# GpSimd clears a small buffer behind each late scatter and early gather, and gathers by the tile instead of in fours

## The chip, the cores and the metric

One core of a Trainium2 chip. The metric is device time in microseconds; a change is judged by the ratio of the new kernel's time to the old one's. The program runs in one launch.

## The reference

Sixteen graphs of 512 tokens with 128 features (8192 tokens in all). First a graph attention layer, then a routed mixture of 16 experts, two per token:

```python
x = x + gnn(layernorm(x), adj, W, a_1, a_2, a_12, W_1, W_2)   # attention over each graph's edges, elu
z = layernorm(x)
topk_vals, topk_idx = top_k(z @ gate_w + gate_b, 2)            # of 16 experts
topk_w = softmax(topk_vals)
h = relu(einsum('bsh,ehf->bsef', z, w1) + b1)                  # f = 256
moe = sum(topk_w * (h @ w2 + b2)[chosen])
y = z + moe
x = x + (y - mean(y)) / sqrt(var(y) + eps) * gamma + beta
```

Only the two chosen experts of a token are needed, and the kernel computes only these.

## The kernel before

The program has two stages that overlap at their seam. In the graph stage a loop over graphs (`turns(body)`) runs attention for graph k, and the router for graph k-3. In the expert stage a loop over `NT` = 158 tiles of 128 token rows, each tile of one expert, runs two matrix products. The tiles come in two sets: tiles 0 to 94 hold the tokens of graphs 0 to 9, tiles 95 to 157 those of graphs 10 to 15.

Tokens get to their tiles through HBM. The router writes for every token and each of its two experts a row number (`slots`). `scatter_row(g, i, j)` on GpSimd then sends 128 rows (part i of graph g, choice j) into the bins with one indirect DMA at L587: 8 scatters a graph, 128 in all. SyncE's queue loads the bins tile by tile into `xg` (four tiles a load, at most 28 tiles ahead). TensorE transposes a batch of four tiles (L1010), multiplies with the first weights (L1023, 16 matmuls a batch; VectorE has copied each tile's weights to `w1_cur` at L1355), ScalarE applies bias and relu (L789), and TensorE multiplies with the second weights (L1036 adds the bias, L1038, 16 matmuls a batch). VectorE finishes a tile at L1386: it scales the product, adds the token row, writes `y` and raises `s_y`. SyncE's queue stores `y` to the results in HBM (L528).

`gather_results(g)` on GpSimd brings a graph's results back to token order: 8 indirect DMAs (L640) into one of six `yy` buffers. Its order is fixed: graph 0 to 15, behind all scatters on the same engine. Each gather waits until enough tiles are finished. `last_tile(g)` is the last tile that can hold a row of graph g: 22 for graph 0, eight more for each further graph up to 94 for graph 9, then 117 for graph 10, up to 157 for graph 15. On top of it a pacing rule asks for five more tiles for every four gathers (`BURST` = 4):

```python
def tiles_for_gather(g, n):
    paced = last_tile(0) + 1 + (g * TPG * K + n) // BURST * (BURST + 1)
    return min(max(last_tile(g) + 1, paced), NT)
```

When a graph's eight gathers have landed, VectorE adds the two choices, takes statistics, normalises and adds the result to `x_sb`; ScalarE supplies a root in between, and SyncE's queue stores the graph (L509). Where this sits in VectorE's tile loop is written out by hand: `STATS[g]` is the tile after which the sum and statistics of graph g begin (tile 46 + 10g before), `CENTRE` one tile later, `FINAL` five, ScalarE's `ROOT` seven, and SyncE's `STORE` 28. Graphs whose tile number lies past the last tile are done behind the loop, one after another; the last graph is done in two halves (`last_part`).

GpSimd also makes the row statistics for the graph stage (`rstds`, L573 and L578), among the scatters.

Of the kernel before, what the change touches and what calls it, by code (L numbers as in the profile page):

```python
# [6 lines left out]
BF16 = mybir.dt.bfloat16  # L7
# [6 lines left out]
P = 128  # L14
# [5 lines left out]
def graph_attention_and_routed_experts(nc, x, adj, W, a_1, a_2, a_12, W_1, W_2, gate_w, gate_b, w1, b1, w2, b2,  # L20
                                       gamma, beta, out):
    G, N, D = x.shape
    TPG = N // P
    TILES = G * TPG
    TOK = G * N
    E, _, F = w1.shape
    FC = F // P
    K = 2
# [14 lines left out]
    NT = sum(REAL)  # L43
# [13 lines left out]
    RB = 4  # L57
    PARTS = 3
    LAST_PARTS = ((0, 2), (2, 4))
    BURST = 4  # L60

    bins = [nc.dram_tensor(f"expert_bins_{u}", (sum(PLACES[:u + 1]) * P, ROW), F32, kind="Internal").ap()
            for u in range(2)]
# [4 lines left out]
    with ExitStack() as ctx:  # L68
        def sb(name, shape, dt=F32):
            return ctx.enter_context(nc.sbuf_tensor(name, shape, dt))  # L70

        def sem(name):
            return ctx.enter_context(nc.semaphore(name))
# [61 lines left out]
        mv = sb("mv", [P, 2 * TPG, 2])  # L135
        var_eps = sb("var_eps", [P, 2 * TPG])
        rstd = sb("rstd", [P, 2 * TPG])
        feat_shift = sb("feat_shift", [P, TPG])
        row_out = sb("row_out", [P, RB, K, TPG, ROW])
        slots = sb("slots", [P, G, TPG, K], U32)  # L140
# [74 lines left out]
        s_mm2, s_y = sem("expert_out_done"), sem("expert_out_made")  # L215
        s_st = [sem(f"results_stored_{u}") for u in range(SG)]
        s_place = sem("places_made")
        s_gap, s_gtanh = sem("gap_made"), sem("gate_tanh_made")
        s_yy = [sem(f"results_loaded_{u}") for u in range(YB)]
        s_fvar = sem("final_var_made")  # L220
# [10 lines left out]
        def wait_for(eng, s, value):  # L231

            if not isinstance(value, int) or value > 0:
                eng.wait_ge(s, value)
# [79 lines left out]
        def pos(t):  # L314

            return t if t < REAL[0] else t - REAL[0] + PLACES[0]

        STATS = {g: 46 + 10 * g for g in range(G - 2)}
        CENTRE = {g: n + 1 for g, n in STATS.items()}
        FINAL = {g: n + 5 for g, n in STATS.items()}  # L320
        ROOT = {g: n + 7 for g, n in STATS.items()}
        STORE = {g: n + 28 for g, n in STATS.items()}

# [14 lines left out]
        def last_tile(g):  # L338

            u = 0 if g < GROUPS[0][1] else 1  # L340
            return min(8 * (g - GROUPS[u][0] + 1) + E - 1, REAL[u]) - 1 + REAL[0] * u

        def tiles_for_gather(g, n):

            paced = last_tile(0) + 1 + (g * TPG * K + n) // BURST * (BURST + 1)
            return min(max(last_tile(g) + 1, paced), NT)

        def last_group(g):

            return group_of(last_tile(g))  # L350

        def chunks_used(u, g):

            def upto(n):
                return -(-min(8 * n + E - 1, REAL[u]) // CH) if n else 0

            n = g - GROUPS[u][0]
            return range(upto(n), upto(n + 1))
# [32 lines left out]
        def stored(eng, q):  # L391

            done = [t for t in range(NT) if stored_as(t) and group_of(t) <= q and group_of(t) % SG == q % SG]
            eng.wait_ge(s_st[q % SG], 16 * len(done))
# [152 lines left out]
        def _(pool):  # L547
# [33 lines left out]
            def scatter_row(g, i, j):  # L581
                r = g % RB
                u = 0 if g < GROUPS[0][1] else 1
                if i == 0 and j == 0:
                    for c in chunks_used(u, g):
                        pool.wait_ge(s_blank_bins[u][c], 16)
                nc.gpsimd.indirect_dma_start(bins[u], bass.IndirectOffsetOnAxis(ap=slots[:, g, i, j:j + 1], axis=0),  # L587
                                             row_out[:, r, j, i, :], None).then_inc(s_bin[r], 16)

            def after_masked(k, i):  # L590
                if has(k, 0):
                    pool.wait_ge(s_em, k * TPG + i + 1)
# [37 lines left out]
            def gather_results(g):  # L630
                b, q = g % YB, last_group(g)
                for old in range(last_group(g - 1) + 1 if g else 0, q + 1):
                    stored(pool, old)
                wait_for(pool, s_sum, g - YB + 1)
                rows = (pos(max(t for t in range(NT) if group_of(t) == q)) + 1) * P
                for i in range(TPG):
                    for j in range(K):
                        pool.wait_ge(s_y, tiles_for_gather(g, i * K + j))
                        done = s_yy_late if g == G - 1 and i >= LAST_PARTS[1][0] else s_yy[b]
                        nc.gpsimd.indirect_dma_start(yy[:, b, i, j * D:(j + 1) * D], None, results[0:rows, :],  # L640
                                                     bass.IndirectOffsetOnAxis(ap=slots[:, g, i, j:j + 1],
                                                                               axis=0)).then_inc(done, 16)
            pool.wait_ge(s_blank_results, 16)
            for g in range(G):
                gather_results(g)
# [437 lines left out]
        def _(dve):  # L1083
# [372 lines left out]
            for t in range(NT):  # L1456
# [15 lines left out]
                if 18 <= t < 18 + 2 * G and t % 2:  # L1472
                    add_beta((t - 18) // 2)
                if graph_at(t, STATS) is not None:
                    final_stats(graph_at(t, STATS))
                    final_variance(graph_at(t, STATS))
# [90 lines left out]
```

## Time and profile before

| | us |
|---|---|
| median of 3 runs | 585.7 (581.51 to 585.93) |
| the profiled execution | 584.36, its span 582.6 |
| last y (L1386) ends | 542.77 |
| last gather's instruction ends | 569.87 |

| engine | busy us | share of span |
|---|---|---|
| TensorE, matmuls | 461.4 | 79% |
| TensorE, weight loads | 389.4 | 67% |
| VectorE | 392.1 | 67% |
| ScalarE | 320.0 | 55% |
| GpSimd | 322.5 | 55% |

The profile names engines PE (TensorE matmuls), PEld (its weight loads), DVE (VectorE), ACT (ScalarE), POOL (GpSimd) and SP (SyncE). A row of a timeline gives the start, the duration, the engine, the line, the operation, what it writes and reads, how many are merged, and in brackets the idle time before it and what ended that. "remote" means that the trace does not show the releaser, "issue" that it shows no wait at all. The granted clock is a share of TensorE's full 2.4 GHz; its lower level is 0.5.

### The profile page before, as it was taken

How to read it: one execution, taken by the hardware profiler on the slowest of the kernel's cores; microseconds unless marked ns; L12 is line 12 of the kernel's file. 1: busy time of each engine (PE TensorE's matmuls, PEld its weight loads, DVE VectorE, ACT ScalarE, POOL GpSimd, SP SyncE). 2: the span in 40 equal slices, each digit the busy share in tenths (PEclk: the TensorE clock that was granted, in tenths of full speed). 3: DMA queues.
4: the chain of work that ended last, by engine and by line, in shares of the span. 5: the costliest groups of instructions: out<-in, count | busy, mean ns of one | idle time of the engine just before them, and what ended most of it. 6: DMA issues, size and time to landing. Idle time of an engine off the chain costs nothing.

```text
span 582.6 us, 11571 instructions
## 1 busy us (share of the span) xinstructions
PE 461.4 (79%) x3193; PEld 389.4 (67%) x3215; DVE 392.1 (67%) x1805; ACT 320.0 (55%) x860; POOL 322.5 (55%) x336
## 2 busy tenths in 40 slices
PE   6899998988989898887935969888969889896000
PEld 5477766676767666667935959788968779695000
DVE  5457988877988889677932726657663936564945
ACT  3888887777778877674613614434534345343000
POOL 3203476665776666556671574647673635565771
PEclk9999999998999999998985978979988969698555
DMA  7646747526664452811221535455554635443421
GB/s 222 220 144 213 239 150 210 184 94 197 198 187 137 116 159 65 267 41 39 55 87 51 133 86 129 115 132 155 155 146 124 160 89 146 108 118 100 125 69 50
DMA packets 82275, 78.84 MB, mean 135 GB/s; under 512 B 7795, under 2 KB 67619, under 8 KB 80934
## 3 DMA queue, kind: packets, MB, share of 16 engines
q1 hardware_dynamic: 73446, 60.99, 36.5%
q0 software_dynamic: 8192, 16.86, 10.3%
q8 instruction: 28, 0.46, 0.4%
q14 instruction: 33, 0.27, 0.2%
q10 hardware_dynamic: 576, 0.26, 0.2%
HBM read 44.44 MB, written 33.65 MB: 134 GB/s over the span
## 4 chain that ended last, share of the span: by engine, by line
PE 36%; DVE 26%; another core or an unknown queue 11%; issue 11%; ACT 11%; POOL 2%; DMA 1%; DVEq 1%; ACTq 1%; POOLq 0%; SPq 0%
PE bank L1023 8%; PE bank L1038 8%; PE bank L872 4%; PE bank L882 3%; PE bank L912 3%; PE bank L890 3%; DVE y L1386 3%; DVE no_edge L1093 2%; POOL yy L640 2%; PE bank L929 2%; ACT relu L677 2%; DVE row_out L1157 2%; PE bank L1010 2%; DVE w_cur L1355 2%
## 5 line engine op out<-in xcount | busy, mean ns | idle before, releaser
L640 POOL DMA_INDIRECT yy<-expert_results,slots x128 | 135.8, 1061 | 96.7 <-DVE y L1386 63.5
L587 POOL DMA_INDIRECT expert_bins<-row_out,slots x128 | 138.3, 1081 | 59.6 <-issue 39.8
L789 ACT ACTIVATE hidT<-bank,b_cols 128x128 f32<-128x128 f32 x316 | 88.7, 388 | 116.0 <-remote 78.9
L1038 PE MATMUL bank<-w_sb,hidT 128*128 x632 | 107.1, 305 | 16.6 <-issue 16.2
L1386 DVE SCALAR_TENSOR_TENSOR y<-bank,xg 128x128 f32<-128x128 f32 x158 | 47.3, 345 | 98.9 <-remote 81.3
L1038 PEld LDWEIGHTS bank<-w_sb,hidT 128*128 128x128 f32 x632 | 91.9, 205 | 21.7 <-issue 18.9
L1023 PE MATMUL bank<-xgT,w_cur 128*128 128x128 f32 x632 | 94.8, 303 | 11.6 <-issue 11.0
L1023 PEld LDWEIGHTS bank<-xgT,w_cur 128*128 128x128 f32 x632 | 87.0, 215 | 17.0 <-issue 16.7
L890 PEld LDWEIGHTS bank<-vh,probT 128*128 128x128 f32 x512 | 63.9, 193 | 16.1 <-issue 14.2
L882 PE MATMUL bank<-featT,qT 128*128 128x512 f32 x128 | 66.2, 599 | 4.9 <-DVE no_edge L1093 2.8
L890 PE MATMUL bank<-vh,probT 128*128 128x128 f32 x512 | 66.0, 277 | 1.2 <-ACT probT L672 1.2
L1115 DVE CUSTOM_DVE_ANT_0 prob<-bank,relu 128x512 f32<-128x512 f32 x64 | 43.3, 683 | 23.4 <-ACT relu L677 23.4
L681 ACT ACTIVATE prob<-prob,row_min 128x512 f32<-128x512 f32 x64 | 46.2, 722 | 22.1 <-DVE row_min L1115 20.6
L573 POOL TENSOR_SCALAR var_eps<-mv 128x4 f32<-128x4 f32 x32 | 8.7, 272 | 87.5 <-DVE mv L1104 87.2
L672 ACT COPY probT<-bank 128x512 f32<-128x512 f32 x64 | 36.3, 586 | 26.3 <-PE bank L872 15.7
L677 ACT ACTIVATE relu<-bank 128x512 f32<-128x512 f32 x64 | 37.7, 591 | 4.4 <-PE bank L882 4.1
L578 POOL TENSOR_TENSOR rstd<-var_eps,half 128x4 f32<-128x4 f32 x32 | 38.2, 1193 | 2.7
L1036 PE MATMUL bank<-b_sum,ones_bf 96*128 x158 | 36.2, 229 | 3.9 <-issue 3.2
L1355 DVE COPY w_cur<-w_all 128x256 f32 x158 | 35.9, 290 | 2.1 <-PE bank L1023 1.4
L872 PEld LDWEIGHTS bank<-ident,prob 128*128 128x128 f32 x256 | 30.4, 145 | 9.1 <-issue 6.1
L872 PE MATMUL bank<-ident,prob 128*128 128x128 f32 x256 | 36.4, 274 | 0.1
L797 ACT ACTIVATE final_root<-final_var 128x4 f32<-128x4 f32 x15 | 3.3, 218 | 50.7 <-DVE final_var L1407 46.5
(153 smaller groups left out, 765.2 us busy)
## 6 DMA issues: line engine op xcount, KB each, us to landing
adj_sb<-in_adj_dram SPq DMA_DIRECT2D x16, 1024.0 KB
expert_bins<-xg SPq DMA_DIRECT2D x10, 1032.0 KB, 8.5
expert_results<-y SPq DMA_DIRECT2D x78, 128.0 KB
xg<-expert_bins SPq DMA_DIRECT2D x38, 258.0 KB
x_sb<-in_x_dram SPq DMA_DIRECT2D x16, 256.0 KB
out_dram<-x_sb SPq DMA_DIRECT2D x15, 256.0 KB
expert_bins<-row_out,slots POOLq DMA_INDIRECT x128
w_all<-in_L_ffn_w_dram SPq DMA_DIRECT2D x1, 2048.0 KB, 13.8
```

Of the source, the lines that this page charges most:

```text
L587: nc.gpsimd.indirect_dma_start(bins[u], bass.IndirectOffsetOnAxis(ap=slots[:, g, i, j:j + 1], axis=0), row_out[:, r, j, i, :], None).then_ ...
L640: nc.gpsimd.indirect_dma_start(yy[:, b, i, j * D:(j + 1) * D], None, results[0:rows, :], bass.IndirectOffsetOnAxis(ap=slots[:, g, i, j:j + 1],
L677: nc.scalar.activation(relu4[:, i % 2, :], bank[i % 2][:, :], ACT.Relu, scale=4.0).then_inc(s_relu, 1)
L681: nc.scalar.activation(prob[:, i, :], prob[:, i, :], ACT.Exp, bias=row_min[:, i:i + 1], scale=-1.0, accum_out=tile_at(row_sum, k, i)).then ...
L789: r = nc.scalar.activation(hidT[:, t % NB, c * P:(c + 1) * P], hidden_of(t, c), ACT.Relu, bias=b1_cols[:, bass.ds(e * FC + c, 1)])
L872: last = nc.tensor.transpose(bank[2 + i % 2][:, c * P:(c + 1) * P], prob[:, i, c * P:(c + 1) * P], ident[:, :])
L882: mm(bank[i % 2][:, :], qT[:, b, i * P:(i + 1) * P], featT[:, b, :], start=False, stop=True).then_inc(s_s, 1)
L890: last = mm(bank[6][:, i * P:(i + 1) * P], probT[:, i, c * P:(c + 1) * P], vh[:, b, c, 0:D], start=(c == 0), stop=(c == TPG - 1))
L1023: m1 = mm(hidden_of(t, c), w1_cur[:, t % WS, c * P:(c + 1) * P], xgT[:, t % NB, :], start=True, stop=True)
L1038: m2 = mm(out_psum(t), hidT[:, t % NB, c * P:(c + 1) * P], w2_sb[:, bass.ds((e * FC + c) * D, D)], start=False, stop=(c == FC - 1))
L1355: V.tensor_copy(w1_cur[:, t % WS, :], w1_all[:, bass.ds(e, 1), :].rearrange("p a f -> p (a f)")).then_inc(s_w1, 1)
L1386: V.scalar_tensor_tensor(out=y[:, y_slot(t), :], in0=out_psum(t), scalar=xg[:, v, D:D + 1], in1=xg[:, v, 0:D], op0=ALU.mult, op1=ALU.add). ...
```

## The change

GpSimd gets a buffer of 280 columns of bf16 (`idle`) and a function `pause` that clears it. The pause stands behind every scatter of graphs 12 to 15 (32 of them) and every gather of graphs 0 to 10 (88). Each clearing waits for the one before it. The rule of fours goes: gather n of graph g now waits for tile `last_tile(g) + 1 + n`. And the tile after which graph g's statistics begin moves from 46 + 10g to 48 + 12g, which moves `CENTRE`, `FINAL`, `ROOT` and `STORE` with it.

```diff
-    BURST = 4
+    PAUSE_BEHIND, PAUSE, PAUSED = (0, 1), 280, 11
...
+        idle_sb = sb("idle", [P, PAUSE], BF16)
...
+        s_pause = sem("pauses_over")
...
-        STATS = {g: 46 + 10 * g for g in range(G - 2)}
+        STATS = {g: 48 + 12 * g for g in range(G - 2)}
...
-        def tiles_for_gather(g, n):
-
-            paced = last_tile(0) + 1 + (g * TPG * K + n) // BURST * (BURST + 1)
-            return min(max(last_tile(g) + 1, paced), NT)
...
                 nc.gpsimd.indirect_dma_start(bins[u], bass.IndirectOffsetOnAxis(ap=slots[:, g, i, j:j + 1], axis=0),
                                              row_out[:, r, j, i, :], None).then_inc(s_bin[r], 16)
+                if g >= G - 4:
+                    pause(j)
+
+            pauses = [0]
+
+            def pause(j):
+
+                if j in PAUSE_BEHIND:
+                    wait_for(pool, s_pause, pauses[0])
+                    nc.gpsimd.memset(idle_sb[:, :], 0.0).then_inc(s_pause, 1)
+                    pauses[0] += 1
...
-                        pool.wait_ge(s_y, tiles_for_gather(g, i * K + j))
+                        pool.wait_ge(s_y, min(last_tile(g) + 1 + i * K + j, NT))
...
+                        if g < PAUSED:
+                            pause(j)
```

## Rows read from the trace of the kernel before

**Rows 1.** The page: busy us, share of the span, instructions.
```profile
PE 461.4 (79%) x3193; PEld 389.4 (67%) x3215; DVE 392.1 (67%) x1805; ACT 320.0 (55%) x860; POOL 322.5 (55%) x336
```

**Rows 2.** Waits: engine, line, releaser: us in total, times, longest.
```profile
DVE y L1386 <- remote: 81.3, 19, 13.5
```

**Rows 3.** Windows: length, then busy (count) of PE, PEld, DVE, ACT, POOL; clock.
```profile
405.50:421.60 16.10, 14.96 (x131) 14.47 (x132) 11.48 (x53) 8.51 (x30) 9.18 (x9) 1.00 0.61 158
421.60:429.00 7.40, 7.40 (x69) 7.32 (x68) 6.96 (x30) 4.96 (x18) 5.95 (x5) 1.00 0.66 180
429.00:438.00 9.00, 4.10 (x16) 2.66 (x15) 3.77 (x19) 1.15 (x4) 7.03 (x7) 0.68 0.47 114
438.00:445.60 7.60, 7.19 (x46) 7.06 (x47) 4.66 (x20) 4.53 (x16) 0.00 (x1) 0.71 0.30 79
...
463.50:470.90 7.40, 3.17 (x10) 2.02 (x10) 2.22 (x10) 1.15 (x4) 5.81 (x6) 0.69 0.40 110
```

**Rows 4.** Windows of L1023 alone: length, PE busy (count), PEld busy (count), clock.
```profile
290.00:320.00 30.00, 6.04 (x32) 5.47 (x32) 0.72 0.27 77
320.00:530.00 210.00, 81.48 (x552) 74.48 (x552) 0.89 0.50 129
```

**Rows 5.** Timeline of PE: first and last of four undisturbed batches of L1023.
```profile
321.20 1.95 PE L1023 MATMUL bank<-xgT,w_cur 128*128 128x128 f32 x16
...
334.57 2.02 PE L1023 MATMUL bank<-xgT,w_cur 128*128 128x128 f32 x16
```

**Rows 6.** Timeline of all engines from 426 to 428.5.
```profile
426.15 1.44 POOL L640 DMA_INDIRECT yy<-expert_results,slots  x1 [0.30 <-issue]
...
426.58 0.89 DVE L1355 COPY w_cur<-w_all 128x256 f32 x4
...
427.78 0.87 DVE L1386 SCALAR_TENSOR_TENSOR y<-bank,xg 128x128 f32<-128x128 f32 x3 [0.30 <-remote]
```

**Rows 7.** Timeline of POOL in the graph stage: scatter, variance instruction, scatter.
```profile
103.92 0.96 POOL L587 DMA_INDIRECT expert_bins<-row_out,slots  x1 [0.31 <-issue]
104.91 0.25 POOL L573 TENSOR_SCALAR var_eps<-mv 128x4 f32<-128x4 f32 x1
...
106.48 1.12 POOL L587 DMA_INDIRECT expert_bins<-row_out,slots  x1 [0.20 <-issue]
```

**Rows 8.** POOL's instructions by line: busy us, mean ns | idle before.
```profile
L640 POOL DMA_INDIRECT yy<-expert_results,slots x128 | 135.8, 1061 | 96.7 <-DVE y L1386 63.5 <-issue 33.2
...
L600 POOL MEMSET b_sum<- 96x2048 bf16 x1 | 1.8, 1802 | 0.0
...
L549 POOL MEMSET before_bf<- 128x128 bf16 x1 | 0.2, 203 | 0.0
```

**Rows 9.** Timeline of POOL: late scatters, and the first and last of 24 gathers.
```profile
286.27 0.42 POOL L573 TENSOR_SCALAR var_eps<-mv 128x4 f32<-128x4 f32 x1 [1.82 <-DVE mv L1104]
...
288.02 1.10 POOL L587 DMA_INDIRECT expert_bins<-row_out,slots  x1 [0.20 <-issue]
...
325.79 0.96 POOL L587 DMA_INDIRECT expert_bins<-row_out,slots  x1 [16.89 <-DVE slots L1326]
...
539.95 0.94 POOL L640 DMA_INDIRECT yy<-expert_results,slots  x1 [5.82 <-DVE y L1386]
...
568.92 0.95 POOL L640 DMA_INDIRECT yy<-expert_results,slots  x1 [0.30 <-issue]
```

**Rows 10.** Timeline of DVE in the tail: the sums' beginnings, last y, last halves.
```profile
540.31 0.68 DVE L1392 TENSOR_TENSOR acc<-yy 128x512 f32<-128x512 f32 x1
...
542.43 0.34 DVE L1386 SCALAR_TENSOR_TENSOR y<-bank,xg 128x128 f32<-128x128 f32 x1
...
545.59 0.68 DVE L1392 TENSOR_TENSOR acc<-yy 128x512 f32<-128x512 f32 x1
...
573.89 0.43 DVE L1494 TENSOR_TENSOR acc<-yy 128x256 f32<-128x256 f32 x1 [0.98 <-DVE x_sb L1423]
...
579.70 0.61 DVE L1528 SCALAR_TENSOR_TENSOR x_sb<-acc,final_rstd,x_sb 128x128 f32<-128x128 f32 x2
```

## The prediction

> **What bounds the kernel now.** Read the busy shares first: no engine is full, TensorE has 79% of the span [rows 1]. So the waits come next. VectorE, which finishes every expert tile at L1386, stood idle 81.3 us in 19 waits of up to 13.5 us whose releaser the trace lost (the view's word is "remote") [rows 2]. It was short of TensorE's results. Third, the windows over single stretches of the expert stage tell why [rows 3]. From 405.5 to 421.6 GpSimd gathers in fours with rests between, and TensorE issues 131 matmuls in 16.1 us. At 421.6 twelve gathers start back to back. For 7.4 us TensorE keeps its pace (69 matmuls); from 429 to 438 it does 16 in 9.0 us. When GpSimd rests (438 to 445.6) TensorE recovers, at a granted clock of 0.71 on the mean, so at half clock (1.2 GHz) for part of it. The same happens at 463.5 to 470.9: 10 matmuls in 7.4 us, GpSimd busy 5.81. So a run of transfers with only 0.30 us between them is what TensorE's stalls go with, and a rest ends them.
>
> How much that costs: undisturbed, a batch of four tiles (16 matmuls of L1023) takes (334.57 - 321.20)/3 = 4.46 us [rows 5]. From 320 to 530 the chip did 552 of them, 34.5 batches, worth 154 us in 210: 56 us lost [rows 4]. From 290 to 320, under sixteen scatters back to back, 2 batches in 30 us: 21 us lost. Together 77 us. Part of the 21 is graph work that shares TensorE; I leave it in and take less than all of it below.
>
> After the last tile (last y ends 542.77) there are 39.8 us of tail, in which 24 gathers are still owed, one every 1.25 us from 539.95 to 569.87 [rows 9, 10].
>
> **The change, part by part.**
>
> *One transfer with its pause.* A gather takes 1061 ns on the mean and 0.94 to 0.95 us undisturbed; the next follows 0.30 us later [rows 8, 9]: 1.36 us on the mean. No row has a memset behind a transfer. The nearest is the variance instruction behind a scatter: 103.92 + 0.96 = 104.88, it starts at 104.91, a gap of 0.03; and a transfer behind a computation starts after 0.20 [rows 7]. The memset itself, 280 columns: 128 columns of bf16 take 203 ns, 2048 columns on 96 partitions 1802 ns [rows 8]; on the line between them, 0.83 ns a column, 280 come to 0.33 us. Its own semaphore was set a transfer earlier, so the wait is taken at nothing; it would cost up to the 0.30 us between two transfers. Period: 1.061 + 0.03 + 0.33 + 0.20 = 1.62 us. Ends: 0.95 + 0.03 + 0.20 + 0.20 = 1.38 with the small memset, and 1.06 + 0.30 + 1.80 + 0.30 = 3.46 with the large one; 280 lies near the small one, so I keep 1.62 and treat 1.8 and more as a rival.
>
> VectorE's copies of weights stretch transfers: the gather of 426.15 took 1.44 us while four copies of L1355 ran [rows 6]. The Trainium skill has the rule behind it (SBUF — State Buffer, Who interferes with whom): a VectorE copy in a two-port mode and GpSimd hold a shared port pair one at a time. By it the memset is stretched as well, and a copy may wait for a memset, at most 0.33 us; the mean of 1061 against 947 already has that stretch in it, so the sum stays.
>
> *What the pause gives TensorE.* Non-transfer time per period goes from 0.30 us to 0.03 + 0.33 + 0.20 = 0.56. Does that suffice? With 0.30 the stall builds up. The nearest row on the other side is that stretched gather: 1.44 - 0.95 = 0.49 us more, so 0.79 us in which GpSimd made no headway; it ended at 427.59 and the y that VectorE lacked was released at 427.78 [rows 6]. Between "no relief" at 0.30 and "relief" at 0.79, 0.56 lies 53% of the way. I take 53% of 77 us: 41 us. Both ends stay: nothing, and all 77.
>
> *The gathers no longer paced in fours.* Before, gather n waited for tile 23 + 5(n // 4); now the first ten groups wait for one tile more per gather. GpSimd, at 1.62 us, is slower than a relieved TensorE (1.11 us a tile), so it runs without a rest from the first paused scatter. Its chain: 16 scatters from 288.02 (group 15's slots come later, after 16.89 us of idling [rows 9], but sooner by its share of the 21 us lost, about 11 of them, so at some 315): 288 + 16 x 1.62 = 314, then 8 scatters to 328, 88 paused gathers x 1.62 = 143 to 471, 40 unpaused x 1.36 = 54 to 525. From the last gather's end to the span's end: 582.6 - 569.87 = 12.7. This chain ends at about 538.
>
> *The last 40 without pause.* They start at about 471 with tiles still to do, back to back, so the old stalls return: two like those of [rows 3], 9.0 - 4.1 and 7.4 - 3.2, about 8 us with the slow clock behind them cut short.
>
> *Statistics moved from tile 46 + 10g to 48 + 12g.* In the loop this is the same work later, hidden under the same matmuls, and it needs its gathers landed: 12 tiles take 13.4 us relieved, eight paused gathers 13.0, so the slack of the first group lasts; it is gone once the period passes 1.67. But only groups 0 to 9 now begin inside the loop, where 0 to 11 did. So groups 10 to 14 lie behind the last y: VectorE from last y to the next group's sum 545.59 - 542.77 = 2.8 (finishing group 9), then 5 x (545.59 - 540.31) = 26.4, the two last halves 573.89 to 580.31 = 6.4, to the end 2.3 [rows 10]: 38 us, against 39.8 before. Here the tail stops being GpSimd's and becomes VectorE's.
>
> *At nothing:* the pauses of group 12's scatters delay the row statistics queued behind them on GpSimd by 3 x 0.26 us, against an idle 1.82 in front of them [rows 9]; without that cover the delay reaches VectorE's rows. SP's stores of finished groups move along with their sums; two more of them follow the loop, behind VectorE's work. The ring of six gather buffers is freed by the statistics, group 6 by those of tile 48, long past by then.
>
> **The sum.** Last y: 542.8 - 41 + 8 = 510. VectorE's tail: 510 + 38 = 548. GpSimd's chain: 538, earlier. Span 548, plus 1.8 around it (584.4 - 582.6), 549.8 us. The profiled execution is 1.3 us under the median of the runs, well within their spread. Forecast: 550 us, 6% faster.
>
> **Rivals.**
>
> 1. *GpSimd becomes the bound.* Chain 288 + 112p + 54 + 12.7. At p = 1.8 it ends at 556, at 1.95 at 573; from p = 2.03 on nothing is won. For it: the large memset row and the stretching copies. Against: 280 columns lie near 128. Time 564 to 579, taking in a relief of only a quarter (542.8 - 19 + 8 + 38 = 570).
>
> 2. *TensorE's stalls have another cause.* Then last y stays at 542.8 and only the tail changes: 542.8 + 38 + 1.8 = 583 us, no difference. For it: the matmuls need no result of those gathers. Against: the stalls end within about 2 us of GpSimd's rest, each time. The Trainium skill speaks for this rival (SBUF — State Buffer, Who interferes with whom): PE and ACT never wait on anyone. By that the pause would buy nothing; the windows disagree as far as they go.
>
> 3. *The opening is too short and the fours are missed* (the other side). Place: tiles 23 to 103, where GpSimd is now never made to rest. Price: 56 us lost beside the 104 gathers ahead of the last y is 0.54 us each; now 120 lie ahead of it, 16 more: 9 us. Last y 551, end 551 + 38 + 1.8 = 591 us, and more if a run without rest keeps TensorE at the 10 matmuls in 7.4 us for longer. It decides from a last y later than 544.6 on. For it: rests of more than 1 us, which the fours gave, are the only ones that the windows show to work for sure.
>
> **Chances.** Relief by a third or more, 530 to 563 us: 0.60, and 550 the likeliest, its own range 535 to 563. Rival 1: 0.13. Rival 2: 0.12. Rival 3: 0.15. A measurement of this kernel tells about 1% from no change; faster by more than that: 0.60 + 0.13 = 0.73; within it (579.8 to 591.6): rival 2 and the low edge of rival 3, 0.14; slower: 0.13. For the range: below 530 (all 77 us back and a shorter period) 0.04, above 592 about 0.13, so 530 to 592; more than 0.6 of it is on the faster side.
>
> **What would show it.** A transfer and its memset every 1.5 to 1.7 us, memset about 330 ns. TensorE's windows between 340 and 470 near 40 matmuls per 4.46 us, granted clock near 1.0 there; the idle of L1386 with a lost releaser well under 81 us. Stalls again after the last paused gather. First gather at 325 to 340, last near 525. Behind the last y about 38 us with VectorE busy, five full groups of 5.3 us. The forecast is wrong if the matmul rate in paused stretches is still near 16 in 9 us (rival 3), if rates and stalls don't change (rival 2), or if the period is 1.8 us or longer (rival 1).

## The result and the profile after

The changed kernel took 573.4 us (median of 10 runs, 566.1 to 582.7) where the kernel before took 585.8 (median of 10) on the same chip: a ratio of 0.982, 95% interval 0.974 to 0.989. That ratio leaves out each kernel's slower executions; the medians alone give 0.979. It is faster by 1.8% (1.1 to 2.6%); the forecast was 6%. The sign was right, and 23 of the 36 us are missing.

The profiled execution took 580.6 us (span 578.8), above the median; a second profile of the same kernel, with a span of 570.3, stands beside it below. First the page's busy line, to set against [rows 1]:

```profile
PE 462.5 (80%) x3193; PEld 388.9 (67%) x3215; DVE 401.9 (69%) x1805; ACT 319.0 (55%) x860; POOL 356.4 (62%) x456
```

GpSimd has 120 instructions and 34 us more, the memsets. Then its instructions by line (count | busy, mean ns | idle before) and a stretch of its timeline, to set against [rows 8, 9]:

```profile
L584 POOL DMA_INDIRECT expert_bins<-row_out,slots x128 | 136.0, 1062 | 39.8 <-issue 34.0 <-DVE slots L1336 4.4 <-DVE row_min L1125 1.4
L648 POOL DMA_INDIRECT yy<-expert_results,slots x128 | 129.5, 1012 | 63.2 <-issue 38.3 <-DMA expert_results<-y 12.6 <-DVE y L1396 12.3
L595 POOL MEMSET idle<- 128x280 bf16 x120 | 42.4, 353 | 0.1
```

```profile
318.36 0.96 POOL L584 DMA_INDIRECT expert_bins<-row_out,slots  x1 [2.31 <-DVE slots L1336]
...
333.61 1.71 POOL L648 DMA_INDIRECT yy<-expert_results,slots  x1 [3.19 <-DMA expert_results<-y]
335.32 0.34 POOL L595 MEMSET idle<- 128x280 bf16 x1
335.82 0.96 POOL L648 DMA_INDIRECT yy<-expert_results,slots  x1 [0.16 <-issue]
336.77 0.36 POOL L595 MEMSET idle<- 128x280 bf16 x1
337.29 0.95 POOL L648 DMA_INDIRECT yy<-expert_results,slots  x1 [0.16 <-issue]
...
553.11 0.94 POOL L648 DMA_INDIRECT yy<-expert_results,slots  x1 [0.30 <-issue]
```

The pause does what it says. The memset takes 353 ns, starts at once behind the transfer, and the next transfer starts 0.16 us behind it: 337.29 - 335.82 = 1.47 us undisturbed. The first gather starts at 333.6, as forecast.

The windows of TensorE's first product (L1033, L1023 before), to set against [rows 4], and two windows of all engines:

```profile
290.00:320.00 30.00, 8.35 (x62) 0.89 0.40 107
320.00:530.00 210.00, 80.42 (x530) 0.90 0.49 127
...
420.00:440.00 20.00, 17.39 (x81) 15.83 (x82) 7.48 (x31) 7.29 (x24) 15.06 (x24) 0.60 0.42 107
470.00:480.00 10.00, 10.00 (x93) 9.90 (x91) 9.52 (x44) 6.57 (x24) 0.00 (x0) 1.00 0.56 147
```

Behind the paused scatters TensorE does 62 matmuls of its first product in 30 us, where it did 32 (41 to 43 in three later traces without these pauses). But from 320 to 530 it does 530, where it did 552: nothing is won there. Where GpSimd happens to rest (470 to 480) TensorE does 93 matmuls in 10 us; from 420 to 440, with a paused gather every 1.5 us for most of it, 81 in 20 us, at a granted clock of 0.60. VectorE's waits for y say the same, against the 81.3 us of [rows 2]:

```profile
DVE y L1396 <- remote: 77.1, 18, 8.0
```

The end of the loop and the groups behind it, on VectorE, to set against [rows 10]:

```profile
539.64 0.68 DVE L1402 TENSOR_TENSOR acc<-yy 128x512 f32<-128x512 f32 x1
541.75 0.34 DVE L1396 SCALAR_TENSOR_TENSOR y<-bank,xg 128x128 f32<-128x128 f32 x1
544.91 0.68 DVE L1402 TENSOR_TENSOR acc<-yy 128x512 f32<-128x512 f32 x1
549.93 0.68 DVE L1402 TENSOR_TENSOR acc<-yy 128x512 f32<-128x512 f32 x1
```

The last y ends at 542.1, where it ended at 542.8 (forecast 510). The tail, from there to the span's end, is 36.7 us (forecast 38), VectorE busy with one group each 5.0 to 5.3 us. In the second profile the last y ends at 533.1 and the tail is 37.2 us.

### The profile page after: what moved, and what is told of

Read it like the earlier page. It is cut to its first block, busy times and chain, and to the rows that moved or that the text cites. A ratio compares the mean times of both kernels' runs of the same rounds, so it can differ in the third digit from the quotient of the medians.

```text
span 578.8 us, 11691 instructions
## 1 busy us (share of the span) xinstructions
PE 462.5 (80%) x3193; PEld 388.9 (67%) x3215; DVE 401.9 (69%) x1805; ACT 319.0 (55%) x860; POOL 356.4 (62%) x456
## 3 DMA queue, kind: packets, MB, share of 16 engines
q0 software_dynamic: 8192, 16.86, 10.6%
## 4 chain that ended last, share of the span: by engine, by line
PE 36%; DVE 36%; issue 11%; another core or an unknown queue 8%; ACT 6%; DVEq 1%; ACTq 1%; DMA 1%; POOL 0%; SPq 0%; POOLq 0%
PE bank L1033 11%; PE bank L1048 10%; DVE prob L1125 3%; DVE bn L1109 2%; PE bank L892 2%; DVE no_edge L1103 2%; DVE y L1396 2%; PE bank L1020 2%; PE bank L882 2%; PE bank L900 2%; DVE row_out L1167 2%; DVE w_cur L1365 2%; DVE acc L1424 2%; DVE z L1138 2%
## 5 line engine op out<-in xcount | busy, mean ns | idle before, releaser
L648 POOL DMA_INDIRECT yy<-expert_results,slots x128 | 129.5, 1012 | 63.2 <-issue 38.3
L584 POOL DMA_INDIRECT expert_bins<-row_out,slots x128 | 136.0, 1062 | 39.8 <-issue 34.0
L799 ACT ACTIVATE hidT<-bank,b_cols 128x128 f32<-128x128 f32 x316 | 87.4, 379 | 105.5 <-remote 75.9
L1033 PE MATMUL bank<-xgT,w_cur 128*128 128x128 f32 x632 | 95.5, 302 | 13.3 <-issue 10.0
L1033 PEld LDWEIGHTS bank<-xgT,w_cur 128*128 128x128 f32 x632 | 86.7, 212 | 19.3 <-issue 19.0
L900 PEld LDWEIGHTS bank<-vh,probT 128*128 128x128 f32 x512 | 63.9, 193 | 15.6 <-issue 14.2
L1125 DVE CUSTOM_DVE_ANT_0 prob<-bank,relu 128x512 f32<-128x512 f32 x64 | 43.0, 682 | 20.6 <-ACT relu L687 20.5
L1365 DVE COPY w_cur<-w_all 128x256 f32 x158 | 45.0, 346 | 1.7 <-issue 1.6
L575 POOL TENSOR_TENSOR rstd<-var_eps,half 128x4 f32<-128x4 f32 x32 | 41.0, 1282 | 2.7
L595 POOL MEMSET idle<- 128x280 bf16 x120 | 42.4, 353 | 0.1
```

Source lines behind the costliest of these rows:

```text
L595: nc.gpsimd.memset(idle_sb[:, :], 0.0).then_inc(s_pause, 1)
L799: r = nc.scalar.activation(hidT[:, t % NB, c * P:(c + 1) * P], hidden_of(t, c), ACT.Relu, bias=b1_cols[:, bass.ds(e * FC + c, 1)])
L900: last = mm(bank[6][:, i * P:(i + 1) * P], probT[:, i, c * P:(c + 1) * P], vh[:, b, c, 0:D], start=(c == 0), stop=(c == TPG - 1))
L1033: m1 = mm(hidden_of(t, c), w1_cur[:, t % WS, c * P:(c + 1) * P], xgT[:, t % NB, :], start=True, stop=True)
L1125: V.tensor_tensor_reduce(prob[:, i, :], bank[i % 2][:, :], relu4[:, i % 2, :], -ALPHA, 3e38, ALU.add, ALU.min, row_min[:, i:i + 1]).then_i ...
L1365: V.tensor_copy(w1_cur[:, t % WS, :], w1_all[:, bass.ds(e, 1), :].rearrange("p a f -> p (a f)")).then_inc(s_w1, 1)
```

## The experiments

Each group below ran on one chip, with the kernel before on the same chip. The median of the kernel before was 585.2, 585.1, 568.3, 565.8 and 583.4 us on the five, so times of different groups are compared by their ratios only, and ends of y between groups with care. A ratio with an interval is formed as that of the result; "by medians" is the quotient of the two medians. The four columns on the right come from one profiled execution a kernel, up to 7.2 us off the kernel's median, and 12.8 us under it for "dense, old tiles again". "Tiles 23 to 103" is the time between the ends of those tiles' y in the trace; "tail" is from the last y's end to the span's end. Tile 23 ends before any gather of that trace starts, between 326 and 340 us in groups 1 and 2, so what lies ahead of it in a "last y" is not the gathers'. "Dense" stands for gathers by the tile, "old tiles" for statistics from tile 46 + 10g.

| kernel | median us | ratio to before | tiles 23 to 103 | 103 to 157 | last y | tail |
|---|---|---|---|---|---|---|
| before (first profile) | | | 127.4 | 83.2 | 542.8 | 39.8 |
| changed (first profile) | 573.4 | 0.982 (0.974 to 0.989) | 132.1 | 80.3 | 542.1 | 36.7 |
| 1 changed again | 574.8 | 0.991 (0.985 to 0.996) | 128.5 | 75.5 | 533.1 | 37.2 |
| 1 pauses alone | 557.2 | 0.958 (0.948 to 0.967) | 116.0 | 76.8 | 522.3 | 38.2 |
| 1 no pauses | 592.3 | 1.006 (0.995 to 1.017) | 137.0 | 80.1 | 556.9 | 39.6 |
| 1 gathers last | 694.1 | | 91.7 | 56.8 | 481.0 | 211.4 |
| 2 plain gathers | 516.7 | | 92.3 | 56.3 | 488.2 | 26.7 |
| 2 fours, new statistics tiles | 570.9 | 0.976 by medians | 113.2 | 75.6 | 519.1 | 49.7 |
| 2 longer pause | 568.6 | 0.972 by medians | 107.9 | 85.1 | 519.8 | 50.9 |
| 2 pause to graph 13 | 552.8 | 0.945 by medians | 111.1 | 76.9 | 515.7 | 36.6 |
| 3 rows in order | 567.8 | 0.999 by medians | 118.4 | 78.1 | 523.2 | 42.8 |
| 3 dense, old tiles | 547.2 | 0.964 (0.955 to 0.972) | 124.0 | 77.4 | 519.0 | 27.0 |
| 3 pause all | 544.3 | 0.954 (0.943 to 0.964) | 112.9 | 63.8 | 500.5 | 43.1 |
| 3 faster fours | 545.8 | 0.960 by medians | 114.0 | 80.2 | 516.2 | 28.1 |
| 4 changed once more | 559.8 | 0.991 (0.986 to 0.996) | 125.3 | 76.2 | 518.8 | 36.7 |
| 4 dense, old tiles again | 554.9 | 0.981 by medians | 107.6 | 80.6 | 510.1 | 30.3 |
| 4 dense, old tiles, pause all | 545.5 | 0.967 (0.961 to 0.974) | 125.3 | 71.1 | 515.0 | 30.5 |
| 4 faster fours, pause all | 539.7 | 0.949 (0.940 to 0.959) | 118.0 | 75.3 | 507.5 | 27.4 |
| 5 the same again | 555.8 | 0.952 (0.946 to 0.958) | 122.3 | 71.4 | 521.9 | 29.0 |
| 5 pause each pair | 551.9 | 0.939 (0.931 to 0.947) | 126.0 | 75.3 | 526.9 | 27.0 |

**Group 1: the parts taken apart.** At this point theory A said that a transfer costs TensorE 0.5 us whatever stands behind it, so that the pause is worth nothing; theory B that the pause relieves, and that dropping the fours eats the relief. The changed kernel again, without an edit:

> The changed kernel once more, for a second profile beside the same runs of the kernel before. Theory A (each software transfer costs TensorE about 0.5 us whatever stands behind it; the gain comes from a tail with fewer gathers owed and from an earlier start): ratio 0.975 to 0.99, last y at 536 to 545 us, tail behind it about 36 us. Theory B (the pause relieves TensorE, and the denser gathers eat the relief): the same time; tiles per us in the paused stretch near 0.6.

Measured: 0.991, last y 533.1, a little outside the bounds of theory A. That alone rules out neither.

The pauses alone, in the kernel before (fours and statistics tiles stay):

```diff
+    PAUSE_BEHIND, PAUSE, PAUSED = (0, 1), 280, 11
...
+                if g >= G - 4:
+                    pause(j)
...
+                        if g < PAUSED:
+                            pause(j)
```

> The kernel before with the 120 pauses alone; the fours and the old statistics tiles stay. A: the pause gives TensorE nothing, last y within 3 us of the kernel before (540 to 546), ratio 0.99 to 1.01. B: the pause does relieve, and with the gathers no denser than before the relief shows whole: last y at 510 to 525, ratio 0.94 to 0.97.

Measured: 0.958, last y 522.3, in a profile 5.2 us above this kernel's median. Theory A is out: the pause gives 20.5 us at the last y. VectorE's wait for y falls to less than half of [rows 2]:

```profile
DVE y L1402 <- remote: 37.8, 12, 7.1
```

The changed kernel without pauses:

```diff
-    PAUSE_BEHIND, PAUSE, PAUSED = (0, 1), 280, 11
+    PAUSE_BEHIND, PAUSE, PAUSED = (), 280, 11
```

> The changed kernel without any pause; gathers by the tile and the new statistics tiles stay. A: as the changed kernel, last y 536 to 545, ratio to the kernel before 0.97 to 0.99. B (and the third rival of the prediction): without pauses the denser gathers are at their worst, last y 551 or later, ratio 1.00 to 1.02.

Measured: 1.006, last y 556.9, 14.1 us later than before. Both lie in theory B's bounds. But not all of the 14.1 us is the price of dropping the fours: tile 23, ahead of the first gather, already ends 7.6 us later (339.7 against 332.1), tiles 23 to 103 take 9.6 us more and the rest 3.1 us less. From tile 23 on it is 6.5 us. The medians say 7.1 us, the interval of the ratio includes no loss at all. TensorE's weight loads show what a stall is, in this kernel's timeline:

```profile
427.90 0.29 PEld L1048 LDWEIGHTS bank<-w_sb,hidT 128*128 128x128 f32 x1 [1.14 <-issue]
429.31 0.29 PEld L1048 LDWEIGHTS bank<-w_sb,hidT 128*128 128x128 f32 x1 [1.13 <-issue]
429.48 0.33 PEld L1033 LDWEIGHTS bank<-xgT,w_cur 128*128 128x128 f32 x1
430.74 0.28 PEld L1033 LDWEIGHTS bank<-xgT,w_cur 128*128 128x128 f32 x1 [0.93 <-issue]
```

One or two loads in the time of one gather (1.25 us), and ahead of most of them a wait for nothing that the profile shows. These waits have no releaser in the trace.

All gathers behind the loop, in the kernel before:

```diff
-            return min(max(last_tile(g) + 1, paced), NT)
+            return NT
...
-        STATS = {g: 46 + 10 * g for g in range(G - 2)}
+        STATS = {}
```

> The kernel before with every gather waiting for the last tile, and all statistics behind the loop. It is longer as a whole, since 128 gathers of 1.25 us follow the last y; only the loop is looked at. A and B (transfers cost TensorE): without the 104 gathers the last y comes 104 x 0.54 = 56 us earlier, near 487, and the matmul windows between 340 and 480 keep 16 of the first product per 4.5 us. Theory C (the stalls have another cause than GpSimd's transfers): last y stays near 543.

Measured: last y 481.0, 61.8 us earlier. Without gathers TensorE keeps its full pace and clock. The statistics left the loop with the gathers in this run; the plain transfers below keep them there, and their last y of 488.2 leaves 54.6 us to the gathers' being indirect. Rival 2 of the prediction (another cause) is out. The window from 340 to 460, all engines:

```profile
340.00:460.00 120.00, 120.00 (x1073) 118.70 (x1072) 58.22 (x224) 70.67 (x238) 0.00 (x0) 1.00 0.47 116
```

This row prices a transfer: 120 us / 1073 = 0.112 us a matmul. The same window of the kernel before, and of the one without pauses and fours:

```profile
340.00:460.00 120.00, 103.03 (x781) 96.93 (x781) 74.33 (x303) 54.71 (x186) 68.53 (x62) 0.89 0.51 132
340.00:460.00 120.00, 97.43 (x737) 90.73 (x735) 62.79 (x250) 47.56 (x160) 74.03 (x70) 0.86 0.50 129
```

The kernel before does 781 matmuls beside 62 transfers, (1073 - 781) x 0.112 / 62 = 0.53 us lost per transfer. Without pauses and fours: 737 beside 70, 0.54. With pauses and fours:

```profile
340.00:460.00 120.00, 107.74 (x841) 100.18 (x840) 87.95 (x338) 57.96 (x198) 94.39 (x136) 0.95 0.57 147
```

841 beside 68 (half of GpSimd's 136 instructions are memsets), 0.38. And the changed kernel, second profile:

```profile
340.00:460.00 120.00, 105.78 (x769) 96.47 (x768) 72.27 (x270) 52.13 (x176) 104.84 (x152) 0.91 0.53 136
```

769 beside 76: 0.45, and 0.50 in the first profile (745 beside 73). Three later traces with fours and pauses of this length give 0.32 to 0.34, a third one of the changed kernel 0.42. So the pause takes 28 to 40% off the price where the fours stay, 7 to 22% where they go, and there more transfers fall into each microsecond. The price is not a constant of the schedule: "dense, old tiles" gives 0.44 in one trace and 0.22 in the other.

**What in a gather costs it** (one run each of groups 2 and 3). The kernel before with plain transfers in place of its gathers:

```diff
-                        nc.gpsimd.indirect_dma_start(yy[:, b, i, j * D:(j + 1) * D], None, results[0:rows, :],
-                                                     bass.IndirectOffsetOnAxis(ap=slots[:, g, i, j:j + 1],
-                                                                               axis=0)).then_inc(done, 16)
+                        nc.gpsimd.dma_start(yy[:, b, i, j * D:(j + 1) * D],
+                                            results[(i * K + j) * P:(i * K + j + 1) * P, :]).then_inc(done, 16)
```

> The kernel before with every gather replaced by a plain transfer of 128 rows of 512 bytes in a row, issued by GpSimd at the same place; it brings the wrong rows, and only its times are looked at. If the bytes and packets of a gather are what TensorE loses time to, the last y stays near 543. If it is the work of making an indirect transfer on GpSimd, the last y goes toward the 481 us of the kernel whose gathers come last.

Measured: 516.7 us, tiles 23 to 103 in 92.3. The window from 340 to 460, and two lines of the page:

```profile
340.00:460.00 120.00, 120.00 (x1067) 118.52 (x1066) 99.53 (x416) 72.05 (x247) 55.47 (x86) 0.99 0.69 183
```

```profile
q0 software_dynamic: 8192, 16.86, 11.4%
...
L640 POOL DMA_DIRECT2D yy<-expert_results x128 | 79.0, 624 | 85.3 <-DVE y L1385 65.3
```

The same queue, the same 8192 packets and bytes as before, more DMA traffic in the window than with gathers (0.69 against 0.51), GpSimd busy for 55 us of it, and TensorE at 1067 of 1073 matmuls. So it is not the bytes, the packets or a GpSimd busy for that long: together they cost 6 matmuls of 1073.

Still indirect, but with row numbers in order:

```diff
+            nc.gpsimd.iota(in_order[:, :], [[P, TPG * K]], base=0, channel_multiplier=1,
+                           allow_small_or_imprecise_dtypes=True)
...
-                                                     bass.IndirectOffsetOnAxis(ap=slots[:, g, i, j:j + 1],
+                                                     bass.IndirectOffsetOnAxis(ap=in_order[:, i * K + j:i * K + j + 1],
```

> The kernel before with every gather still indirect, but its 128 row numbers counted up in order, the same rows as the plain transfers read; it brings the wrong rows, and only its times are looked at. If making an indirect transfer is what TensorE loses time to: last y 535 to 550, as before. If it is the spread of the rows in HBM: last y 485 to 492, as with plain transfers.

Measured: 567.8 us beside 568.3 of the kernel before on that chip, so no difference. The last y at 523.2 is earlier than expected, but this chip is faster as a whole. The row of the window tells it better: 791 matmuls beside 66 transfers, 0.48 us each, near the 0.53 of before.

```profile
340.00:460.00 120.00, 104.68 (x791) 97.23 (x789) 75.37 (x316) 54.41 (x186) 71.08 (x66) 0.91 0.52 136
```

Which rows are read doesn't matter. What costs is that the transfer is indirect.

**Group 2: fours, length and reach of the pause.** The pauses alone, with the new statistics tiles:

```diff
-        STATS = {g: 46 + 10 * g for g in range(G - 2)}
+        STATS = {g: 48 + 12 * g for g in range(G - 2)}
```

> The changed kernel with its rule of fours put back: pauses, fours, new statistics tiles. It differs from the pauses alone (0.958) in the statistics tiles only. Theory B (pause relieves, dropping the fours takes most of it back): 0.955 to 0.965, last y at 518 to 526 us, tail about 38 us. Rival (the statistics tiles are what the changed kernel loses by): 0.985 to 0.995, as the changed kernel.

Measured: 0.976, between the two. The last y (519.1) is theory B's, 14.0 and 23.0 us ahead of the two profiles of the changed kernel, from which this one differs by the fours alone; the tail, 49.7, is 11 us longer than expected. Its timeline shows why (GpSimd and VectorE):

```profile
537.66 0.94 POOL L654 DMA_INDIRECT yy<-expert_results,slots  x1 [0.30 <-issue]
538.27 0.38 DVE L1418 BATCH_NORM_AGGREGATE final_mv<-bn 128x2 f32<-128x6 f32 x4 [1.96 <-remote]
538.91 0.94 POOL L654 DMA_INDIRECT yy<-expert_results,slots  x1 [0.30 <-issue]
540.15 0.94 POOL L654 DMA_INDIRECT yy<-expert_results,slots  x1 [0.30 <-issue]
541.40 0.94 POOL L654 DMA_INDIRECT yy<-expert_results,slots  x1 [0.30 <-issue]
541.77 0.17 DVE L1423 TENSOR_SCALAR final_var<-final_mv 128x4 f32<-128x4 f32 x1 [3.12 <-remote]
...
547.39 0.16 DVE L1450 SCALAR_TENSOR_TENSOR final_half<-final_rstd 128x4 f32<-128x4 f32 x1 [4.32 <-remote]
```

Gathers run back to back here, one every 1.25 us. Up to 530.9 VectorE's steps follow each other at once beside them; from 533 on VectorE waits 1.8 to 4.3 us between steps that each need only the step before. The last of these waits ends at 547.4, 2.6 us behind the last gather's instruction (543.89 + 0.94), and from 549 on the same steps follow at once. The trace's semaphore events show what a step waits for: VectorE's own update of the semaphore, recorded 0.01 us behind the end of a step in the calm stretch, comes 1.6 to 4.4 us behind it here. The `final_mv` step ends at 538.65, its update is recorded at 541.75, and the next step starts at 541.77. So beside these indirect transfers VectorE's semaphore updates come late. With the fours 20 gathers are owed at the last y; the changed kernel owes 8 to 10, and in its tail no wait of VectorE is longer than 0.5 us.

A pause twice as wide:

```diff
-    PAUSE_BEHIND, PAUSE, PAUSED = (0, 1), 280, 11
+    PAUSE_BEHIND, PAUSE, PAUSED = (0, 1), 560, 11
```

> The pauses alone, twice as wide (560 columns, an estimated 0.58 us by the slope between the 353 ns of 280 columns and the 1802 ns of 2048). If TensorE's loss per transfer falls with the opening behind it, as from 0.53 us (none) to 0.37 us (280 columns) in tiles 23 to 103, it comes to about 0.25 us, these 80 tiles take 108 us instead of 116, and the last y is near 512. If 280 columns already give all that an opening can give, the 80 tiles stay at 116 and the last y near 522 or later, since GpSimd then needs 6.8 us for four transfers against some 7 us for five tiles.

Measured: tiles 23 to 103 in 107.9, the time expected of a relief that grows with the opening. But only 54 gathers ran in that stretch, where 63 to 64 do with the short pause, so a part of it is fewer gathers: (107.9 - 91.7) / 54 = 0.30 us each, against 0.31 to 0.38 in the four traces with the short pause. Twice the width gives little more per transfer, if anything. And the last y is 519.8, not 512: GpSimd fell behind, the late tiles took 85.1 us with 54 transfers beside them (43 with the short pause), and the tail 50.9. The time is worse, 0.972 against 0.958.

Pauses to graph 13:

```diff
-    PAUSE_BEHIND, PAUSE, PAUSED = (0, 1), 280, 11
+    PAUSE_BEHIND, PAUSE, PAUSED = (0, 1), 280, 14
```

> The pauses alone, extended to the gathers of graphs 11 to 13, so that every gather ahead of the last y is paused. If the unpaused gathers are what holds the last 54 tiles at 76.8 us (56.8 without gathers), they fall to 70 to 73 and the last y comes at 516 to 519, ratio 0.945 to 0.955. If not, 522 and 0.958.

Measured: 552.8 us and 515.7, as if the unpaused gathers mattered; but the late tiles took 76.9 as without it, and the earlier last y comes from the stretch ahead. By the mechanism that it was to test, inconclusive.

**Group 3: the statistics tiles, and the fours made faster.** The changed kernel with its old statistics tiles:

```diff
-        STATS = {g: 48 + 12 * g for g in range(G - 2)}
+        STATS = {g: 46 + 10 * g for g in range(G - 2)}
```

> The changed kernel with its old statistics tiles (46 + 10g); pauses and gathers by the tile stay. If the statistics move is what costs the tail: last y as in the changed kernel (533 to 539), two whole groups fewer behind it (2 x 5.3 = 10.6 us of VectorE), so a tail near 27 us and a time of 560 to 566. If the move was needed because the gathers come late, VectorE waits for gathers in the loop and the last y is past 545, time 575 or more.

Measured: 0.964 and a tail of 27.0, as expected of two groups fewer behind the loop.

A pause behind every gather, with fours and old tiles:

```diff
-    PAUSE_BEHIND, PAUSE, PAUSED = (0, 1), 280, 14
+    PAUSE_BEHIND, PAUSE, PAUSED = (0, 1), 280, 16
```

> Fours and pauses, with the pause behind every gather to the last one. Back-to-back gathers in the tail delay VectorE's steps there by 2 to 4 us each (seen in the run of fours with the new statistics tiles). If the pause frees those steps: tail 33 to 36 us, time 548 to 552. If the tail is set by the gathers alone, 21 of them at 1.5 instead of 1.25 us: 5 us longer, 556 to 558.

Measured: 0.954, tail 43.1 with 24 gathers owed. The tail is 4.9 us longer than the 38.2 of the pauses alone, as expected of a tail set by the gathers. VectorE's waits in it show this:

```profile
514.35 0.69 DVE L1408 TENSOR_TENSOR acc<-yy 128x512 f32<-128x512 f32 x1 [5.97 <-DMA yy<-expert_results,slots]
526.13 0.69 DVE L1408 TENSOR_TENSOR acc<-yy 128x512 f32<-128x512 f32 x1 [6.65 <-DMA yy<-expert_results,slots]
```

All four waits of the tail end with a gather's landing, none lies between dependent steps. So the paused gathers no longer delay those steps, and the tail is longer all the same. The gain is in the loop, which up to the last y runs the same program as the one with pauses to graph 13: there the last 54 tiles took 76.9 us, here 63.8. A single trace of that stretch settles no difference of this size.

Fours every 4.5 tiles, pauses to graph 13:

```diff
-            paced = last_tile(0) + 1 + (g * TPG * K + n) // BURST * (BURST + 1)
+            paced = last_tile(0) + 1 + (g * TPG * K + n) // BURST * 9 // 2
```

> Fours and pauses to graph 13, the fours every 4.5 tiles instead of every five. Some ten gathers more ahead of the last y, at 0.37 us each: last y 518 to 523; ten fewer owed behind it, at 1.25 us: tail 26 to 29 us, time 545 to 550. If the shorter rest undoes the pause (TensorE's loss back at 0.5 us for each of 114 transfers): last y 535 to 540 and a time of 563 to 568.

Measured: 545.8 us, 0.960 on a faster chip than the one that the expected times were made for; last y 516.2, tail 28.1. The tail is as expected. As shares of 585 us the two expected times are 0.93 to 0.94 and 0.96 to 0.97: by the time the shorter rest did undo a part of the pause, and the price in the window from 340 to 460, 0.41 us (810 matmuls beside 71 gathers), is above the 0.32 to 0.38 of fours every five tiles.

**Group 4: the changed kernel and three variants on one chip.** First the changed kernel, without an edit:

> The changed kernel, as the measure for the next three on the same chip: ratio 0.975 to 0.995, tail 36 to 38 us.

Measured: 0.991, tail 36.7.

With the old statistics tiles:

```diff
-        STATS = {g: 48 + 12 * g for g in range(G - 2)}
+        STATS = {g: 46 + 10 * g for g in range(G - 2)}
```

> The changed kernel with its old statistics tiles, beside the changed kernel. If the moved tiles cost the two groups that they push behind the loop: tail 26 to 28 us and 10 us less time than the changed kernel, ratio 0.96 to 0.975. If the difference seen before was the chip's: the same time as the changed kernel within 4 us.

Measured: 554.9 us against 559.8; the six times go from 538.3 to 557.6, so the time alone settles little, and the trace is of one of the shortest. The tail is 30.3 where the changed kernel's is 36.7; 26 to 28 was expected.

That kernel with a pause behind every gather:

```diff
-    PAUSE_BEHIND, PAUSE, PAUSED = (0, 1), 280, 11
+    PAUSE_BEHIND, PAUSE, PAUSED = (0, 1), 280, 16
```

> As the second, with a pause behind every gather, the last 40 too. If the unpaused gathers bring back stalls, tiles 103 to 157 take 65 to 70 us instead of 76, and the time is 5 to 10 us under the second's. If not, it is the same within 3 us.

Measured: 545.5 us, 0.967; the last 54 tiles in 71.1 us beside 36 gathers, where the changed kernel took 76.2 beside 40 on this chip. The difference of 5 us is no larger than that between the three traces of the changed kernel (75.5 to 80.3), so a cost of the unpaused gathers is not shown.

The fours every 4.5 tiles of group 3, with a pause behind every gather:

```diff
-    PAUSE_BEHIND, PAUSE, PAUSED = (0, 1), 280, 14
+    PAUSE_BEHIND, PAUSE, PAUSED = (0, 1), 280, 16
```

> Fours every 4.5 tiles with the old statistics tiles and a pause behind every gather. If fours beat gathers by the tile: last y 5 to 12 us earlier than in the third, tail 28 to 31 us, time 3 to 8 us under it. If the steady period matters and not the grouping: the same as the third within 3 us.

Measured: 539.7 us, 0.949, 5.9 us under the third. The last y is 7.5 us earlier, 4.4 of them already at tile 23; the tail 27.4 is 3.1 us shorter.

**Group 5: many short rests or fewer long ones.** The last kernel again, and beside it one with a rest behind each pair:

```diff
-    PAUSE_BEHIND, PAUSE, PAUSED = (0, 1), 280, 16
+    PAUSE_BEHIND, PAUSE, PAUSED = (1,), 600, 16
```

> Fours every 4.5 tiles, old statistics tiles, a pause behind every gather, once more on another draw of the chip: ratio to the kernel before 0.94 to 0.96.

> As the first, with one pause of 600 columns (an estimated 0.63 us from the 589 ns that 560 columns took) behind each pair of transfers instead of 280 columns behind each one: the mean period stays near 1.5 us. If one transfer's own opening must be long enough, longer openings at half the places relieve as much or more: time within 4 us of the first or under it. If every transfer needs its own opening, the pairs bring stalls back: 8 to 15 us longer than the first.

Measured: 0.952 (0.946 to 0.958) and 0.939 (0.931 to 0.947). Pairs did not bring the 8 to 15 us that a missing opening behind every second transfer would have cost: for the time, a transfer needs no opening of its own. The ratio is the lowest that has an interval, 6% under the kernel before; by medians it is 0.946, where the pauses to graph 13 gave 0.945. Its one profile (span 553.9, above its median) doesn't show a gain over the other: 777 matmuls from 340 to 460, where the other does 830, both beside 71 gathers.

## Why the prediction missed

*The bound, right.* TensorE is slowed by GpSimd's transfers. Of the 56 + 21 = 77 us taken as lost, 61.8 came back at the last y when gathers and statistics left the loop, and 54.6 when the gathers were plain, against the 56 that the prediction put on the gathers.

*One transfer with its pause, right.* 1.47 us undisturbed against 1.62; memset 353 ns against 330. VectorE's weight copies lengthen beside the memsets from 290 to 346 ns, within the 0.33 us that the prediction allowed a copy to wait. The chain of GpSimd ends later than forecast, its last gather at 554 instead of 525, because the tiles come later. Rival 1 (GpSimd as the bound) didn't occur: GpSimd still idled 15.6 us, from 465.5 to 481.1, until tile 118 was done.

*The relief, the step that failed.* "Between 'no relief' at 0.30 and 'relief' at 0.79, 0.56 lies 53% of the way. I take 53% of 77 us: 41 us." The opening is 0.35 + 0.16 = 0.51 us, near enough. It gives 542.8 - 522.3 = 20.5 us at the last y with the fours kept, half of the term. With the fours gone, from tile 23 on, it gives 13.1 and 4.7 us in the two profiles. The prediction's own sign stayed out too: 40 matmuls per 4.46 us between 340 and 470 were to come, and 28 to 29 did from 340 to 460, where the kernel before did 29. The end "relief at 0.79" had no row behind it: the stretched gather of 426.15 lies in the 7.4 us in which TensorE still kept its pace [rows 3], so it ended no stall, and a stall began at 429. Nor does a longer opening free TensorE: with 0.75 us behind every gather (560 columns) the price is still 0.30 us.

*The fours, the second miss.* The prediction's sum took the fours away for nothing, 542.8 - 41 + 8 = 510, and left their price to rival 3: 9 us, a last y at 551. Without pauses it is 9.6 us in the place that rival 3 named, tiles 23 to 103, and 6.5 us from there to the end. With pauses, where the last y stands at 519.1 with the fours and at 533.1 and 542.1 without, it is 14.0 to 23.0 us. One part after another: -20.5 for the pauses, -3.2 for the moved tiles, +14.0 or +23.0 for dropping the fours, so -9.7 or -0.7 us at the last y where the sum had -33. Rival 3 was right in its mechanism and near in its price, and wrong in that it let the pause do nothing.

*The last 40 gathers, not settled.* 8 us were set. Pausing them changed the last 54 tiles by nothing (76.9 against 76.8) in one pair of traces and by 5 us in another, within what traces of one kernel differ by.

*The tail, right in size, but half of the account.* 38 us were set, 36.7 and 37.2 measured, and VectorE sets it as said. But it was held against the 39.8 of before, where GpSimd owed 24 gathers from 539.95 on, 21 of them behind the last y. With the gathers by the tile only 8 to 10 are owed there, and the old statistics tiles then give 27.0 and 30.3: the moved tiles throw away 6 to 10 us that the earlier gathers had won. With the fours kept, the moved tiles are worse still, 49.7 against 38.2.

*Rival 2, out.* It was drawn from the rows and the Trainium skill was named for it (SBUF — State Buffer, Who interferes with whom): "PE and ACT never wait on anyone". The same section says "DMA never contends with a compute engine". Plain transfers agree with both (1067 of 1073 matmuls). Indirect ones disagree with what the prediction drew from the first: 0.53 us of TensorE each. Whether a port is the cause no run here shows.

*What stays open.* By what way an indirect transfer holds up TensorE's next instruction, and VectorE's semaphore updates. That the two are one cause is not shown: TensorE's waits carry no releaser. A late fetch of instructions is not seen: from 429 to 438 in the kernel before, the stall of [rows 3], and from 531 to 547.4 in the run of fours with new statistics tiles, the profile's instruction queues moved no packet. The Trainium skill (DMA: Bandwidth & Descriptors, SWDGE vs HWDGE vs iDMA) says that GpSimd appends descriptors for its DMAs, direct and indirect ones, to rings in SBUF. The page of the profile shows one software queue and 8192 packets for both kinds, and only the indirect kind costs TensorE time, so as far as packets count what is written to the rings, that can't be the whole of it. Half-size gathers were not tried.

## What to carry to other kernels

Price an indirect transfer on GpSimd by what the other engines lose beside it, not by GpSimd's busy time alone: here 0.53 us of TensorE each, taken from a run with the transfers moved out of the loop. Spread them with rests, keep the grouping that already gives rests while adding more (here dropping it cost 14 to 23 us at the last y), and hold each part of a change apart: a relief and a denser schedule in one edit hid a gain of 4% behind a net of 1 to 2%. When work leaves the tail, move what is timed by hand toward the new end, not away from it.

## What the runs showed of the hardware that was not expected

- Plain transfers on GpSimd's queue, four in a row at 0.62 us each, leave TensorE at 1067 of 1073 matmuls in 120 us; indirect ones of the same bytes bring it to 781.
- In a run of indirect transfers back to back, VectorE's dependent steps came 1.8 to 4.3 us apart, because its semaphore updates were recorded 1.6 to 4.4 us behind the steps' ends; 0.01 us in calm stretches. With a pause behind each transfer no such wait showed in the tail.
- The median of one and the same kernel before was between 565.8 and 585.8 us on the chips of these runs.
- GpSimd's memset: 353 ns for 280 columns of bf16 and 589 for 560, so 0.84 ns a column and 117 ns beside. VectorE's weight copies took 346 ns on the mean with the pauses, 290 before and 290 in the changed kernel without pauses.
